# Value products in runs of two units, narrow sums of squares, a rectifier inside ScalarE's pass, and new instruction orders

### What does this kernel compute?

```python
h = relu(layernorm(x))
q, k, v = h @ Wq.T, h @ Wk.T, h @ Wv.T                 # layer 0
rel = adj.T * (q @ k.T)
x = x + (rel / norm(rel, axis=2)) @ v
h = relu(layernorm(x))                                 # layer 1: 8 heads of 32
scores = q @ k.T / sqrt(32) + (1 - adj) * -1e9
x = x + (softmax(scores) @ v) @ Wo + bo
h = relu(layernorm(x)) @ W                             # layer 2
e = leaky_relu(s1[:, :, None] + s2[:, None, :], 0.2) * adj
x = x + elu(softmax(e, axis=2) @ h + beta * h)
h = relu(layernorm(x))                                 # layer 3
x = x + max over n of relu(adj @ h + b)
```

### What does the change do?

`probsT` holds four units in place of two, and `weigh_values` multiplies two units in one call; the orders put the first two of the four calls apart and the last two side by side at an iteration's end. The sums of squares of layer 0 move four columns of ones in place of 128, so that each batch fills four columns of the bank. ScalarE's four passes over layer 2's bank use the function Prelu with the slope 0.2 in place of Identity, and VectorE's separate rectifier and its semaphore go. The steps of all five engines are put in new orders; the diff is cut to TensorE's whole order and to the parts of ScalarE's and VectorE's at the two ends of their lists.

```diff
@@ -213,11 +213,10 @@
         probs = sb("probs", [P, 4, HQ, N])
         sums = sb("sums", [P, UNITS, HQ])
         rsums = sb("rsums", [P, UNITS, HQ])
-        probsT = sb("probsT", [P, 2, HQ, N])
+        probsT = sb("probsT", [P, 4, HQ, N])
         attT1 = pair("attT1", [P, C, COLS])
         hp = sb("hp", [P, GB, D + 2])
         s_true = sb("s_true", [P, GB, 2])
-        e_sum = sb("e_sum", [P, GB, N])
         e_leaky = sb("e_leaky", [P, GB, N])
         e_masked = sb("e_masked", [P, GB, N])
         max2, negmax2, sum2, rsum2 = (sb(n, [P, GB]) for n in ("max2", "negmax2", "sum2", "rsum2"))
...
@@ -500,7 +498,7 @@
                     pe.wait_ge(relsq_ready.sem, relsq_ready.at(g, 1))
                     for b in range(GB):
                         s = slice(b * N, (b + 1) * N)
-                        last = mm(R0.tensor[:, s], relsq[:, s], ones[:], start=True, stop=True)
+                        last = mm(R0.tensor[:, b * GB:(b + 1) * GB], relsq[:, s], ones[:, 0:GB], start=True, stop=True)
                     last.then_inc(R0.filled.sem, 1)
                 else:
                     fill(R0, g, step)
...
@@ -554,18 +552,21 @@
                 last.then_inc(PT.filled.sem, 1)
 
             @for_group
-            def weigh_values(g, u):
-                m, b = divmod(u, GB)
-                if b == 0:
-                    fill(PV, g, m)
-                pe.wait_ge(PT.drained.sem, PT.drained.at(g, u + 1))
-                if u == 0:
+            def weigh_values(g, pair_):
+
+                units = (2 * pair_, 2 * pair_ + 1)
+                if units[0] % GB == 0:
+                    fill(PV, g, units[0] // GB)
+                pe.wait_ge(PT.drained.sem, PT.drained.at(g, units[-1] + 1))
+                if pair_ == 0:
                     for n in range(2):
                         pe.wait_ge(R1[n].drained.sem, R1[n].drained.at(g, 4))
-                for h in range(HQ):
-                    last = mm(PV.tensor[h * HD:(h + 1) * HD, b * N:(b + 1) * N],
-                              v1[g.parity][:, b, m * P + h * HD:m * P + (h + 1) * HD], probsT[:, u % 2, h, :],
-                              start=True, stop=True, tile_position=(0, h * HD))
+                for u in units:
+                    m, b = divmod(u, GB)
+                    for h in range(HQ):
+                        last = mm(PV.tensor[h * HD:(h + 1) * HD, b * N:(b + 1) * N],
+                                  v1[g.parity][:, b, m * P + h * HD:m * P + (h + 1) * HD], probsT[:, u % 4, h, :],
+                                  start=True, stop=True, tile_position=(0, h * HD))
                 if b == GB - 1:
                     last.then_inc(PV.filled.sem, 1)
...
@@ -613,70 +614,66 @@
 
             def iteration(i):
                 g0, g1, g2, g3, g4, g5 = (i.ahead(-lag) for lag in range(LAST + 1))
-                values(g3, 0)
                 layer0(g1, 2)
-                values(g3, 1)
-                weigh_values(g4, 6)
-                weigh_values(g4, 7)
+
+                scores(g3, 3)
+                project_out(g4, 0)
                 turn1(g2, 0)
-
-                scores(g3, 3)
                 turn1(g2, 1)
-                layer0(g1, 3)
-                project_out(g4, 0)
                 layer2(g5, 7)
                 turn_probs(g3, 0)
-
-                scores(g3, 4)
+                layer0(g1, 3)
                 layer2(g5, 8)
                 keys(g2, 0)
+                keys(g2, 1)
+                layer2(g5, 9)
+
+                scores(g3, 4)
+                turn_probs(g3, 1)
                 layer0(g1, 4)
-                layer2(g5, 9)
                 project_out(g4, 1)
-                keys(g2, 1)
                 queries(g2, 0)
-                turn_probs(g3, 1)
+                turn_probs(g3, 2)
                 layer0(g1, 5)
                 weigh_values(g3, 0)
 
                 scores(g3, 5)
-                turn_probs(g3, 2)
                 layer0(g1, 6)
                 layer3(g5, 0)
+                turn_probs(g3, 3)
 
                 scores(g3, 6)
+                layer3(g5, 1)
+                layer0(g1, 7)
+
+                scores(g3, 7)
+                layer2(g4, 0)
                 weigh_values(g3, 1)
-                turn_probs(g3, 3)
-                layer3(g5, 1)
-                weigh_values(g3, 2)
-
-                scores(g3, 7)
-                layer0(g1, 7)
-                layer2(g4, 0)
-                queries(g2, 1)
+                layer0(g1, 8)
                 turn_probs(g3, 4)
                 layer2(g4, 1)
-                layer0(g1, 8)
-                weigh_values(g3, 3)
+                queries(g2, 1)
 
                 scores(g2, 0)
-                turn_probs(g3, 5)
                 layer2(g4, 2)
                 layer0(g1, 9)
                 layer2(g4, 3)
+                turn_probs(g3, 5)
 
                 scores(g2, 1)
-                weigh_values(g3, 4)
-                turn_probs(g3, 6)
                 layer2(g4, 4)
                 layer0(g0, 0)
+                values(g2, 0)
+                turn_probs(g3, 6)
                 layer2(g4, 5)
-                weigh_values(g3, 5)
+                layer0(g0, 1)
+                turn_probs(g3, 7)
+                layer2(g4, 6)
 
                 scores(g2, 2)
-                layer0(g0, 1)
-                layer2(g4, 6)
-                turn_probs(g3, 7)
+                values(g2, 1)
+                weigh_values(g3, 2)
+                weigh_values(g3, 3)
 
             iterations(iteration)
...
@@ -771,8 +768,8 @@
                     act.wait_ge(R2.filled.sem, R2.filled.at(g, 7))
                     act.wait_ge(s_ready.sem, s_ready.at(g, 1))
                     for b in range(GB):
-                        last = activation(e_sum[:, b, :], R2.tensor[:, b * N:(b + 1) * N], ACT.Identity,
-                                          bias=s_true[:, b, 0:1])
+                        last = activation(e_leaky[:, b, :], R2.tensor[:, b * N:(b + 1) * N], ACT.Prelu,
+                                          bias=s_true[:, b, 0:1], alpha=ALPHA)
                     last.then_inc(R2.drained.sem, 1)
                 elif k == 7:
                     copy_out(R2, g, 7, att2T[:].rearrange("p b n -> p (b n)"))
...
@@ -812,37 +809,31 @@
 
             def iteration(i):
                 g0, g1, g2, g3, g4, g5 = (i.ahead(-lag) for lag in range(LAST + 1))
-                layer0(g1, 1)
-                layer2(g5, 6)
-
-                exps(g3, 1)
-                values(g3, 0)
+                softmax2(g5, 0)
                 layer0(g1, 2)
-                attention_out(g4, 1)
-                softmax2(g5, 0)
                 relu_hT1(g2, 0)
                 relu_hT1(g2, 1)
+                layer2(g5, 7)
+                probs_out(g3, 0)
                 layer0(g1, 3)
-                layer2(g5, 7)
                 layer2(g5, 8)
 
                 exps(g3, 2)
-                probs_out(g3, 0)
                 keys(g2, 0)
...
@@ -851,16 +842,22 @@
                 layer2(g4, 1)
                 probs_out(g3, 4)
                 attention_out(g3, 0)
+                layer2(g4, 2)
+                queries(g2, 1)
+                layer2(g4, 3)
+
+                exps(g2, 0)
                 probs_out(g3, 5)
-                layer2(g4, 2)
-
-                exps(g2, 0)
-                layer2(g4, 3)
-                queries(g2, 1)
                 layer2(g4, 4)
                 layer0(g0, 0)
+                probs_out(g3, 6)
                 layer2(g4, 5)
-                probs_out(g3, 6)
+                values(g2, 0)
+                layer0(g0, 1)
+                layer2(g4, 6)
+
+                exps(g2, 1)
+                attention_out(g3, 1)
 
             iterations(iteration)
...
@@ -955,7 +952,7 @@
 
                     if counts(rnorm_ready.at(g, 0)):
                         dve.wait_ge(rnorm_ready.sem, rnorm_ready.at(g, 0))
-                    v.tensor_copy(normsq[:], R0.tensor[:, 0:COLS:N]).then_inc(R0.drained.sem, 1)
+                    v.tensor_copy(normsq[:], R0.tensor[:, 0:GB * GB:GB]).then_inc(R0.drained.sem, 1)
                 else:
                     half = k - 8
                     dve.wait_ge(R0.filled.sem, R0.filled.at(g, k + 1))
...
@@ -1049,9 +1046,6 @@
                     low_out(R2, g, k, hT2, k, hT2_high)
                 else:
                     dve.wait_ge(R2.drained.sem, R2.drained.at(g, 7))
-                    v.scalar_tensor_tensor(e_leaky[:], e_sum[:], ALPHA, e_sum[:], ALU.mult, ALU.max)\
-                        .then_inc(leaky_ready.sem, 1)
-                    dve.wait_ge(leaky_ready.sem, leaky_ready.at(g, 1))
 
                     if counts(exp2_ready.at(g, 0)):
                         dve.wait_ge(exp2_ready.sem, exp2_ready.at(g, 0))
...
@@ -1150,61 +1144,61 @@
 
             def iteration(i):
                 g0, g1, g2, g3, g4, g5 = (i.ahead(-lag) for lag in range(LAST + 1))
-                queries(g3, 1)
+                layer2(g5, 7)
 
                 maxima(g3, 2)
-                layer0(g1, 1)
```

(87 more changed lines are left out.)

### Where does the old version spend its time?

The page is one execution under the profiler, slowest core; times in us unless marked ns, Lnnn a source line. Parts: engine busy times, 40 slices in busy tenths (PEclk is TensorE's granted clock), DMA queues, the critical chain, the costliest instruction groups (busy, mean ns, idle before and its releaser), DMA issues.

```text
span 1399.6 us, 34715 instructions
## 1 busy us (share of the span) xinstructions
PE 1293.3 (92%) x11029; PEld 924.0 (66%) x11029; DVE 1177.3 (84%) x4880; ACT 1070.1 (76%) x3545; POOL 900.4 (64%) x1355
## 2 busy tenths in 40 slices
PE   3689999999999999999999999999999999998653
PEld 2356777777777777777777777777777777765421
DVE  3457899999999999999999999999999999987542
ACT  3147888888888888888888888888888888887622
POOL 1236687666776777767667677776767777864521
PEclk9699999999999999999999999999999999999965
DMA  3033233223332333322332233322333233322000
GB/s 103 16 91 99 85 106 106 77 76 107 107 100 76 107 99 107 98 77 85 107 106 91 85 103 103 106 87 78 95 106 107 81 94 99 92 92 80 27 16 15
DMA packets 111460, 122.24 MB, mean 87 GB/s; under 512 B 10544, under 2 KB 94768, under 8 KB 111280
## 3 DMA queue, kind: packets, MB, share of 16 engines
q1 hardware_dynamic: 111280, 120.04, 28.3%
HBM read 69.67 MB, written 50.33 MB: 86 GB/s over the span
## 4 chain that ended last, share of the span: by engine, by line
PE 83%; issue 4%; DVE 4%; POOL 3%; ACT 3%; DMA 1%; SPq 1%; POOLq 0%; DVEq 0%; ACTq 0%
PE R L466 38%; PE PT L553 8%; PE PV L566 6%; PE R L459 6%; PE O L466 5%; PE S L544 5%; PE R L603 4%; PE R L610 4%; PE R L508 4%; PE R L503 2%; ACT hp L690 1%; PE R L586 1%; PE R L598 1%; POOL probs L1313 1%; POOL xhat L1243 1%
## 5 line engine op out<-in xcount | busy, mean ns | idle before, releaser
L752 ACT ACTIVATE probs<-scores,negmax 128x128 f32<-128x128 f32 x1024 | 395.6, 393 | 6.6 <-DVE negmax L1008 6.6
L1313 POOL TENSOR_TENSOR probs<-probs,rsums 128x512 f32<-128x512 f32 x256 | 277.4, 1089 | 111.4 <-DVE rsums L1018 110.8
L1008 DVE CUSTOM_DVE_ANT_0 scores<-S,mask 128x128 f32<-128x128 f32 x1024 | 234.8, 286 | 10.8 <-PE S L544 6.6
L1243 POOL TENSOR_SCALAR xhat<-x,negmean,rstd 128x256 f32<-128x256 f32 x384 | 232.0, 616 | 10.7
L752 ACT ACTIVATION_READ_ACCUMULATOR probs<-scores,negmax 128x1 f32 x1024 | 197.5, 193 | 0.0
L916 DVE BATCH_NORM_STATS2 stats<-x 128x6 f32<-128x256 f32 x512 | 185.8, 415 | 9.4 <-DMA x<-in_x 5.0
L553 PE MATMUL PT<-ident,probs 128*128 128x128 f32 x1024 | 159.2, 278 | 4.0 <-ACT probsT L690 4.0
L696 ACT ACTIVATE hT_high<-R 128x512 f16<-128x512 f32 x192 | 110.6, 591 | 59.6 <-PE R L459 58.4
L910 DVE SCALAR_TENSOR_TENSOR hT_low<-R,hT_high 128x512 f16<-128x512 f32 x192 | 128.7, 684 | 30.1 <-ACT hT_high L696 26.1
L1303 POOL TENSOR_TENSOR relsq<-relT 128x512 f32<-128x512 f32 x32 | 33.3, 1040 | 184.7 <-DVE relT L949 184.7
L459 PE MATMUL R<-ident,xhat 128*128 128x128 f32 x768 | 122.4, 284 | 20.1 <-DVE hT_low L910 8.2
(11 more groups left out here) (177 smaller groups left out, 3773.4 us busy)
## 6 DMA issues: line engine op xcount, KB each, us to landing
k_stack<-k_spill SPq DMA_DIRECT2D x192, 128.0 KB, 3.1
q_stack<-q_spill SPq DMA_DIRECT2D x192, 128.0 KB, 2.8
x<-in_x SPq DMA_DIRECT2D x32, 512.0 KB, 5.3
k_spill<-k SPq DMA_DIRECT2D x64, 256.0 KB, 2.6
q_spill<-q SPq DMA_DIRECT2D x64, 256.0 KB, 3.1
out<-x SPq DMA_DIRECT2D x32, 512.0 KB, 3.3
x<-in_L_gnn_Wq SPq DMA_DIRECT2D x2, 256.0 KB, 4.8
x<-in_L_gnn_Wk SPq DMA_DIRECT2D x2, 256.0 KB, 5.0
```

Source lines behind the costliest of these rows:

```text
L752: last = activation(probs[:, u % 4, h, :], scores1[:, u % 2, h, :], ACT.Exp, scale=-1.0, bias=negmax[:, u, h:h + 1], accum_out=sums[:, u, ...
L1008: last = v.tensor_tensor_reduce(scores1[:, u % 2, h, :], S.tensor[:, h * N:(h + 1) * N], mask1[:], -1.0, BIG, ALU.add, ALU.min, negmax[:, ...
L1243: p.tensor_scalar(dst[:, b, :], src[:, b, :], negmean[n][:, b:b + 1], rstd[n][:, b:b + 1], ALU.add, ALU.mult).then_inc(ready.sem, 1)
L1313: p.tensor_tensor(probs[:, u % 4, :, :], probs[:, u % 4, :, :], rsums[:, u, :].unsqueeze(2).to_broadcast([P, HQ, N]), ALU.mult)\
```

### How fast was the old version?

| | before |
|---|---|
| median of three runs | 1399.07 us (1394.84 to 1400.23) |
| profiled execution, its own time / its span | 1401.42 us / 1399.6 us |
| busy in the span: PE, PEld, DVE, ACT, POOL | 92%, 66%, 84%, 76%, 64% |
| busy from 600 to 800 us: PE, DVE, ACT, POOL | 199.00, 185.77, 169.29, 140.81 of 200 us |
| granted TensorE clock from 600 to 800 us | 1.00 |
| chain that ended last | PE 83%, issue 4%, DVE 4%, POOL 3%, ACT 3% |
| ACT, high part out of PV (L696, 128x512) | 64 times, mean 597 ns |
| DVE, low part out of PV (L1027, 128x512) | 64 times, mean 686 ns |
| DVE, masking and maxima of layer 2 (L1059, 128x128) | 128 times, mean 364 ns |
| DVE, masking and maxima of layer 1 (L1008, 128x128) | 1024 times, mean 286 ns |
| DVE, leaky rectifier of layer 2 (L1052, 128x512) | 32 times, mean 688 ns |
| ACT, sum ahead of the rectifier (L774, 128x128) | 128 times, mean 367 ns |

### What was expected?

TensorE was taken to bound the steady part. Value products (28 us) and sums of squares (8 us) save 36 us, the rectifier nothing; with a quarter given back in waits, 27 us remains: 1372 us, range 1350 to 1398.

### Did it help?

Slower: a run takes 3.8% more time than it did.

| | before | after |
|---|---|---|
| median of four runs | 1399.65 us | 1452.26 us (1451.07 to 1453.84) |
| ratio to before | | 1.038, 95% interval 1.0356 to 1.0404 |
| profiled execution, its own time / its span | 1401.42 / 1399.6 us | 1451.55 / 1449.8 us |
| period of a group (start to start of the turning of `att2b`) | 39.0 us | 40.7 us, 42.4 in 5 of the 27 from 161 to 1269 us |
| TensorE's wait for `att2b`, whole run | 8.7 us | 72.9 us |

The change made the kernel slower by 3.8%. First the page after (busy time of the engines, and the chain that ended last), then the window from 600 to 800 us, with the busy time of PE, PEld, DVE, ACT and POOL.

The account below looks back on a forecast made before the run.

Parts of the forecast that it names:

- TensorE bounds the steady part: From 600 to 800 us TensorE is busy 199.00 of 200 us, so only work leaving its own list saves time.
- Value products: TensorE's runs of value matmuls, merged into fewer, longer ones: 3.4 to 2.5 us a group, 28 us over 32 groups.
- Sums of squares: TensorE's eight matmuls of 0.95 us, moving four columns: 0.1 to 0.5 us a group less, 8 us in all.
- The rectifier: Its removal takes 0.69 us a group off VectorE; credited nothing as TensorE is bound, Prelu costing what Identity does.
- The orders give back a quarter of the gain: Waits in the engines' new orders were put at a quarter of the 36 us, leaving 27 us.
- The way to a slower time: At an iteration's end, 1.5 us waited in each of 32 groups costs 48 us: 1411 us; slower by over 0.5%, chance 0.13.

### Why was the prediction wrong?

The prediction was 1372 us with a range of 1350 to 1398; the kernel took 1452.26 us. The main cause is one that the prediction did not have: the new orders of GpSimd and VectorE put GpSimd's 2.35 us addition of the bias beside VectorE's four `att2b` (the attention weights of layer 2), which then take 2.92 us in place of 1.14, and TensorE, which turns them next, waits 2.17 us for them in nearly every group, 72.9 us in the run against 8.7 before. With that addition one step later and all else of the change kept, the kernel took 1391.28 us. With a useless second addition put into the kernel before, over the same instructions, that kernel rose from about 1400 to 1467.63 us in a single run. With the addition back at its old place in GpSimd's list and all else of the change kept, the kernel took 1422.77 us, as `att2b`, in its new place in VectorE's list, still starts under the end of it.

The steps one by one:

- "TensorE bounds the steady part, so only what leaves its own list counts." True of the kernel before, at 199.00 busy of 200 us, but no longer with the new lists: after, it was busy for 188.06 of 200 us. A full engine says what a saving in its list can give, and nothing of what a new wait can cost.
- Value products, 0.9 us a group. The pace was right: a run of 32 takes 1.01 us (forecast 1.04), and two of sixteen 0.58 each, so that the runs themselves went from 2.7 to 2.2 us. The 0.4 us from fewer gaps did not come. TensorE's time per group without its waits, period times busy share, was 39.02 x 199.00 / 200 = 38.8 us before and 38.91 x 197.05 / 200 = 38.3 us with the addition moved one step later: 0.5 us less for the whole change, 16 us over 32 groups, where 36 was forecast. Counted from the start of each matmul to that of the next, without idle time, over ten groups, the value products took 0.56 us less and the sums of squares 0.14 us less, but everything else together 0.17 us more. So four gaps ahead of value products are gone, and the new order loses more than that at other joints.
- Sums of squares, 0.1 to 0.5 us a group, 8 us in all in the middle. The eight matmuls went from 0.95 to 0.81 us: 0.14 a group, 4.5 us in all. Within the range, at its low end: with 4 columns to move in place of 128 the eight still take 0.81 us.
- The rectifier: nothing. ScalarE's pass takes 369 ns with Prelu and took 367 with Identity, and both kernels load one activation table in the whole run, so Prelu's price was right. What the lost 688 ns of VectorE are worth no run showed by itself.
- The orders give back a quarter of the gain, 9 us. This is the step that failed. It was put as a share of the gain, with no wait worked out for it. TensorE's wait for `att2b` alone rose by 64 us. Less the 16 us saved that is 48, and five groups at the lower clock, 1.7 us longer each, add 8: some 56 us, where the kernel is 52.6 us slower.
- The way to a slower time, a wait of the output projection for the last value products. It did not come: TensorE's wait for their low part (`attT_low`) is 2.6 us after and 4.7 before, over the whole run. That the time could end slower by new waits was on record, but at another place and of another kind.

What could have been read beforehand: `att2b` has both its tensors in SBUF, and in the trace of the kernel before the longest `att2b` took 994 ns, where the median is 347, at 1258.4 us, beside a division on GpSimd. The same trace shows another such instruction of VectorE beside GpSimd's work in most groups, as in this stretch of its timeline.

```profile
640.35 0.69 DVE L1089 SCALAR_TENSOR_TENSOR x<-e_z,x 128x512 f32<-128x512 f32 x1
644.00 1.04 POOL L1303 TENSOR_TENSOR relsq<-relT 128x512 f32<-128x512 f32 x1 [5.24 <-DVE relT L949]
644.62 0.97 DVE L1089 SCALAR_TENSOR_TENSOR x<-e_z,x 128x512 f32<-128x512 f32 x1
645.00 1.49 POOL L1313 TENSOR_TENSOR probs<-probs,rsums 128x512 f32<-128x512 f32 x1
```

The same instruction takes 0.69 us alone and 0.97 us when GpSimd is at work as it starts, and GpSimd's next one, 1.04 us elsewhere, takes 1.49. Looking for every place in the new orders where a long instruction of GpSimd comes to lie over one of VectorE with two operands in SBUF could have found the addition, with 2.35 x 32 = 75 us as the most that it could hold VectorE up.

### What carries over to other kernels?

When an order is laid out anew, check which instructions of GpSimd and VectorE come to run side by side, and not only which wait for which: here a GpSimd addition that no engine waited for cost 61 us by its place alone (1452.26 us, and 1391.28 one step later). In the trace the sign is an instruction whose mean grows though its shape and operands stayed (354 to 763 ns); look at what the other engine does in that stretch before blaming a semaphore. And a saving on a full engine is a gain only up to the first new wait: count the waits of the new order as carefully as the work that leaves.

### What did the runs show of the hardware that had not been expected?

An `att2b`, with two tensors in SBUF, that started while a GpSimd addition or division ran was held until that had ended: in the changed kernel, in the kernel before with a second addition, and in the changed kernel with the addition back at its old place, each one so caught ended 0.15 us behind GpSimd's instruction. In the changed kernel one of the four in a group is caught and takes 2133 ns in the median (2430 at most), and the others take 340; with the addition moved one step later none was over 353 ns. With the addition at its old place two of the four are caught, as the division follows the addition directly: the second of them takes 1124 ns. The wait also goes the other way: in the kernel before, GpSimd's normalisation of 128x256, 554 ns by itself, took 1061 ns in the median where VectorE's separate rectifier, whose two reads are both from SBUF, lay beside it. Instructions of VectorE that read one tensor from PSUM ran beside the same addition at their usual 0.28 and 0.68 us. The Trainium skill, SBUF — State Buffer, section "Who interferes with whom", states: "A DVE instruction with two SBUF inputs contends with a GpSimd instruction that reads SBUF". The trace of the changed kernel agrees: with GpSimd's addition from 609.17 to 611.51 us and `att2b` from 609.53, VectorE's four ended 0.93 us behind it, and 1.14 us is what they take alone.

In the kernel with TensorE's turning of `att2b` put later, the granted clock fell to about half (0.55 and 0.51, the 1.2 GHz level) right behind an idle time of 2.31 us, with matmuls of 512 columns at 0.63 us in place of 0.38. In the changed kernel most groups idled for 2.17 us and kept the full clock, while in 5 of the 27 from 161 to 1269 us it fell behind the same wait, and the period was 42.4 us in place of 40.7.
